# Ten normalisations: ACT writes the odd row tiles, VectorE the even ones

## The diff under test

VectorE writes tiles 0, 2, 4 and 6, ACT tiles 1, 3, 5 and 7. Where VectorE subtracts the mean and multiplies by the inverse deviation, ACT computes scale times row plus offset in one activation, with the offset, minus mean times inverse deviation, written by one new VectorE instruction. The semaphore that counted the tiles becomes one for the even and one for the odd ones; others tell ACT that the scales, the offset and its own first pass are there.

```diff
@@ -151,10 +151,13 @@
         rstd = st.sb("rstd", [P, NT])
         scale = st.sb("scale", [P, NT])
         tmp = st.sb("tmp", [P, NT])
+        offset = st.sb("offset", [P, NT])
         rows = keep if keep is not None else u if norm == "ln" and not both else st.sb("rows", [P, NT, D])
         wcol = st.sb("wcol", [P, DC])
         weight_in, var_ready, root_ready = st.sem("weight_in"), st.sem("var_ready"), st.sem("root_ready")
-        rows_ready, turned, hi_ready = st.sem("rows_ready"), st.sem("turned"), st.sem("hi_ready")
+        even_ready, odd_ready, u_ready = st.sem("even_ready"), st.sem("odd_ready"), st.sem("u_ready")
+        scales_ready, offset_ready = st.sem("scales_ready"), st.sem("offset_ready")
+        turned, hi_ready = st.sem("turned"), st.sem("hi_ready")
         made = st.sem("made")
         block = st.block()
         mean, var = mv[:, :, 0], mv[:, :, 1]
@@ -182,7 +185,7 @@
                 settle(dve)
                 nc.vector.scalar_tensor_tensor(tmp[:, :], tmp[:, :], -0.5, root[:, 0, :], ALU.mult, ALU.mult)
                 settle(dve)
-                nc.vector.scalar_tensor_tensor(dst[:, :], tmp[:, :], 1.5, dst[:, :], ALU.add, ALU.mult)
+                nc.vector.scalar_tensor_tensor(dst[:, :], tmp[:, :], 1.5, dst[:, :], ALU.add, ALU.mult).then_inc(scales_ready, 1)
                 settle(dve)
 
             for t in range(NT):
@@ -202,6 +205,8 @@
                 nc.vector.tensor_scalar(root[:, 0, :], var, eps, None, ALU.add).then_inc(var_ready, 1)
             dve.wait_ge(root_ready, 1)
             inverse_root(rstd)
+            if norm == "ln":
+                nc.vector.scalar_tensor_tensor(offset[:, :], mean, -1.0, rstd[:, :], ALU.mult, ALU.mult).then_inc(offset_ready, 1)
             if both:
 
                 nc.vector.tensor_tensor(tmp[:, :], var, rstd[:, :], ALU.mult)
@@ -209,22 +214,22 @@
                 nc.vector.tensor_tensor(tmp[:, :], tmp[:, :], rstd[:, :], ALU.mult)
                 settle(dve)
                 nc.vector.tensor_scalar(root[:, 0, :], tmp[:, :], rms_eps, None, ALU.add).then_inc(var_ready, 1)
-                for t in range(NT):
+                for t in range(0, NT, 2):
                     nc.vector.tensor_scalar(u[:, t, :], src[:, t, :], mv[:, t, 0:1], rstd[:, t:t + 1],
                                             ALU.subtract, ALU.mult)
                 dve.wait_ge(root_ready, 2)
                 inverse_root(scale)
-                for t in range(NT):
+                for t in range(0, NT, 2):
                     nc.vector.tensor_scalar(rows[:, t, :], u[:, t, :], scale[:, t:t + 1], None,
-                                            ALU.mult).then_inc(rows_ready, 1)
+                                            ALU.mult).then_inc(even_ready, 1)
             else:
-                for t in range(NT):
+                for t in range(0, NT, 2):
                     if norm == "rms":
                         nc.vector.tensor_scalar(rows[:, t, :], src[:, t, :], rstd[:, t:t + 1], None,
-                                                ALU.mult).then_inc(rows_ready, 1)
+                                                ALU.mult).then_inc(even_ready, 1)
                     else:
                         nc.vector.tensor_scalar(rows[:, t, :], src[:, t, :], mv[:, t, 0:1], rstd[:, t:t + 1],
-                                                ALU.subtract, ALU.mult).then_inc(rows_ready, 1)
+                                                ALU.subtract, ALU.mult).then_inc(even_ready, 1)
             if weight_dram is not None:
                 dve.wait_ge(weight_in, 16 * DC)
             for b in range(BATCH):
@@ -237,9 +242,28 @@
 
         @block.scalar
         def _(act):
-            for n in range(2 if both else 1):
-                act.wait_ge(var_ready, n + 1)
+            act.wait_ge(var_ready, 1)
+            nc.scalar.activation(root[:, 1, :], root[:, 0, :], ACT.Sqrt).then_inc(root_ready, 1)
+            if both:
+                act.wait_ge(var_ready, 2)
                 nc.scalar.activation(root[:, 1, :], root[:, 0, :], ACT.Sqrt).then_inc(root_ready, 1)
+                act.wait_ge(offset_ready, 1)
+                for t in range(1, NT, 2):
+                    nc.scalar.activation(u[:, t, :], src[:, t, :], ACT.Identity, bias=offset[:, t:t + 1],
+                                         scale=rstd[:, t:t + 1]).then_inc(u_ready, 1)
+                act.wait_ge(scales_ready, 2)
+                act.wait_ge(u_ready, NT // 2)
+                for t in range(1, NT, 2):
+                    nc.scalar.activation(rows[:, t, :], u[:, t, :], ACT.Identity, scale=scale[:, t:t + 1]).then_inc(odd_ready, 1)
+            elif norm == "rms":
+                act.wait_ge(scales_ready, 1)
+                for t in range(1, NT, 2):
+                    nc.scalar.activation(rows[:, t, :], src[:, t, :], ACT.Identity, scale=rstd[:, t:t + 1]).then_inc(odd_ready, 1)
+            else:
+                act.wait_ge(offset_ready, 1)
+                for t in range(1, NT, 2):
+                    nc.scalar.activation(rows[:, t, :], src[:, t, :], ACT.Identity, bias=offset[:, t:t + 1],
+                                         scale=rstd[:, t:t + 1]).then_inc(odd_ready, 1)
             if weight_dram is not None:
                 act.wait_ge(weight_in, 16 * DC)
             for b in range(BATCH):
@@ -257,7 +281,7 @@
                     for j in range(TPB):
                         t = TPB * b + j
                         if c == 0:
-                            pe.wait_ge(rows_ready, t + 1)
+                            pe.wait_ge(odd_ready if t % 2 else even_ready, t // 2 + 1)
                         last = nc.tensor.transpose(ps[:, DC * b + c, j * P:(j + 1) * P],
                                                    rows[:, t, c * P:(c + 1) * P], core.ident[:, :])
                     last.then_inc(turned, 1)
```

## The program it belongs to

```python
def _layernorm(x, eps=1e-05):
    return (x - mean(x)) / sqrt(var(x) + eps)
def rmsnorm(x, w):
    return x * rsqrt(mean(square(x)) + EPS) * w

x = x + A(_layernorm(x))
x = x + F(_layernorm(x))      # F: attn = attention(rmsnorm(h, norm1_w)); h = h + attn
x = x + B(_layernorm(x))      #    out = h + moe(rmsnorm(h, norm2_w))
x = x + F(_layernorm(x))
x = x + C(_layernorm(x))
x = x + G(_layernorm(x))
x = x + D(_layernorm(x))
x = x + G(_layernorm(x))
```

## Baseline

| what | value |
|---|---|
| median of 3 runs | 2379.5 us (2373.73 to 2384.2) |
| profiled execution, its time | 2379.26 us |
| its span | 2377.2 us |
| TensorE (PE) busy | 1970.2 us, 83% |
| weight load (PEld) busy | 1603.5 us, 67% |
| VectorE (DVE) busy | 1333.8 us, 56% |
| ScalarE (ACT) busy | 1080.6 us, 45% |
| GpSimd (POOL) busy | 743.0 us, 31% |
| mean granted clock of TensorE | 0.907 of full speed |

### Its profile

How to read it: one execution, slowest core, us unless ns; L and a number is a source line. 1 busy time by engine, 2 the same in 40 slices (tenths; PEclk the granted TensorE clock), 3 DMA queues, 4 the chain that set the end, 5 groups by cost and what they waited for, 6 DMA issues and landing times. The chain is left out here.

```text
span 2377.2 us, 36492 instructions
## 1 busy us (share of the span) xinstructions
PE 1970.2 (83%) x11757; PEld 1603.5 (67%) x11757; DVE 1333.8 (56%) x3404; ACT 1080.6 (45%) x2806; POOL 743.0 (31%) x829
## 2 busy tenths in 40 slices
PE   2689998696788679999599499999999579888956
PEld 1568887596576557888499388888887456666643
DVE  6767776323455567777511456566664456665643
ACT  1245554221354235555222377777774226565631
POOL 0344443232344245444123000000003134445531
PEclk9689999798799689999799799999999779999977
DMA  0200000795122200000299200000000023233211
GB/s 26 97 1 1 1 1 1 269 335 190 35 60 53 92 31 1 1 1 1 94 315 331 72 14 14 13 13 13 22 1 27 25 44 54 64 66 71 53 39 42
DMA packets 108241, 153.70 MB, mean 65 GB/s; under 512 B 13422, under 2 KB 65940, under 8 KB 107572
## 3 DMA queue, kind: packets, MB, share of 16 engines
q1 hardware_dynamic: 101492, 137.60, 19.7%
q0 software_dynamic: 4416, 12.06, 1.3%
q10 hardware_dynamic: 2176, 2.10, 0.3%
HBM read 118.76 MB, written 19.20 MB: 58 GB/s over the span
## 5 line engine op out<-in xcount | busy, mean ns | idle before, releaser
L1981 POOL TENSOR_TENSOR pt_lo<-grown,pt_hi 128x512 fp32r<-128x512 f32 (+1 forms) x192 | 191.4, 1007 | 291.4 <-ACT pt_hi L2050 290.5
L2151 DVE TENSOR_REDUCE shift<-ps 128x1 f32<-128x256 f32 (+3 forms) x384 | 170.1, 449 | 183.3 <-PE ps L2287 182.8
L851 POOL TENSOR_TENSOR prob<-prob,share 128x128 f32<-128x128 f32 (+3 forms) x256 | 184.4, 720 | 270.8 <-DVE share L905 269.9
L946 ACT ACTIVATE pt_hi<-ps 128x128 fp32r<-128x128 f32 (+3 forms) x256 | 112.1, 438 | 217.9 <-PE ps L1000 217.5
L898 DVE TENSOR_REDUCE shift<-ps 128x1 f32<-128x128 f32 (+3 forms) x256 | 125.0, 488 | 128.7 <-PE ps L992 123.3
L990 PE MATMUL ps<-kt,qt 128*128 128x128 f32 (+3 forms) x512 | 185.2, 444 | 0.2 <-ACT prob L937 0.2
L2307 PE MATMUL ps<-queries_in,keys_in 128*128 128x256 f32 (+3 forms) x384 | 151.4, 394 | 31.9 <-DMA queries_in<-m_lo 31.9
L1542 PE MATMUL ps<-xt,up 128*128 128x128 f32 x1472 | 175.3, 278 | 0.1
L1542 PEld LDWEIGHTS ps<-xt,up 128*128 128x128 f32 x1472 | 171.6, 195 | 0.5 <-issue 0.4
L2282 PE MATMUL ps<-keys_in,queries_in 128*128 128x256 f32 (+3 forms) x384 | 142.2, 373 | 28.3 <-DVE shift L2151 14.2
L2559 POOL TENSOR_TENSOR prob<-prob,share 128x512 f32<-128x512 f32 x32 | 35.8, 1118 | 405.6 <-DVE share L2712 405.6
(11 more groups left out here) (479 smaller groups left out, 5575.6 us busy)
## 6 DMA issues: line engine op xcount, KB each, us to landing
up<-in_L_ffn_w SPq DMA_DIRECT2D x92, 512.0 KB, 6.0
dn<-in_L_ffn_w SPq DMA_DIRECT2D x46, 512.0 KB, 5.0
outs<-o SPq DMA_DIRECT2D x24, 240.0 KB, 2.4
wq<-in_L_ffn_wq SPq DMA_DIRECT2D x2, 2048.0 KB
wo<-in_L_ffn_wo SPq DMA_DIRECT2D x2, 2048.0 KB, 15.8
given<-rows SPq DMA_DIRECT2D x4, 1024.0 KB
queries_in<-u SPq DMA_DIRECT2D x16, 256.0 KB
queries_in<-u SPq DMA_DIRECT2D x8, 512.0 KB
```

The source lines that it names most:

```text
L851: nc.gpsimd.tensor_tensor(prob[:, d, 0:keys(n)], prob[:, d, 0:keys(n)], share[:, d, :].to_broadcast([P, keys(n)]), ALU.mult).then_inc(p_no ...
L1981: G.tensor_tensor(pt_lo[halves(n)], grown[:, n % TPB, 0:queries_of(tile(n)[2])], pt_hi[halves(n)].bitcast(F32), ALU.subtract).then_inc(pt_ ...
L2151: V.tensor_reduce(shift[:, g % 2, n % GROUP:n % GROUP + 1], ps[:, SB + s_use(n) % 2, 0:keys], axis=AX, op=ALU.max, negate=True).then_inc(s ...
```

## Timing with the edit

New time over old: 0.9962, so close to no change.

The changed kernel takes 2369.45 us (median of 11 runs, 2367.74 to 2374.12) against 2379.2 us before (11 runs): ratio 0.9962, 95% interval 0.995 to 0.9973. That is 9.75 us less between the medians and about 9 us by the ratio. The profiled execution took 2369.45 us.

A forecast was written before the change was run, and what follows sets the result against it. Normalisation was taken as an uncovered chain across engines, so savings there come off the span: 0.9 - 0.2 + 2.2 + 4 = 6.9 us of 2379.5, giving 2372.6. Predicted 2373 us, range 2364 to 2381.

The forecast's parts named there:

- the narrow layers: Two narrow-attention layers, GpSimd's casts overlapping the tiles: TensorE's end over 2 us earlier, counted as 2 us each, 4 us.
- the RMS normalisations: Two RMS normalisations, 0.27 us tiles, VectorE's low halves staying the limit: a loss of about 0.1 us each.
- the plain layers: State-space, segment-memory and two routed layers: fourth tile and TensorE's end earlier, about 0.25 us each, 0.9 us together.
- Nothing covers a normalisation: All normalisations: a chain across engines that nothing else covers, so time leaving the chain comes off the span.
- about one tile behind the casts: Narrow-attention layers: with ACT taking four tiles, VectorE finishes its own about one tile after GpSimd's casts.
- The reserve kept back: Narrow-attention layers: low halves may run into the casts, so 2 us each counted instead of over 2 us.
- Both steps: Normalisation passing eight tiles twice: halving the first pass brings the second scale 1.3 us forward; 1.1 us, twice, 2.2 us.
- the 0.4 to 0.5 us estimated: One ACT tile: halfway between 0.21 us for 8 columns and 0.60 us for 512, plus something for operands per row.
- the 0.3 us forecast: Plain layer normalisations: two engines bring the fourth tile some 0.3 us earlier, and TensorE's end with it.
- The way to the other side: All ten normalisations: 0.6 us ACT tile holds evictions back 0.6 us, low halves still wait for GpSimd; 2386 us.

## Looking back

### Why the prediction was right, and which of its terms were off

The prediction was 2373 us, 2364 to 2381, with a sum of 6.9 us saved; measured are 2369.45 us and, in the ten normalisations of the trace, 8.66 us saved. The range also holds no change at all, so a time inside it says little; the terms say more. Two of them were too small (the narrow layers by 1.0 us, the RMS normalisations by 0.8 us, with the wrong sign), and the plain layers' was too large by 0.3 us, which hid part of that. Added up as stated, four times 0.25 us is 1.0, not 0.9. Some 0.8 us of the 8.66 came with a higher granted clock of TensorE, which the prediction did not foresee: an estimate, from each stretch with a raised clock against its like without.

The main cause: in layers B and D GpSimd's casts hold up VectorE's tile writes, and ACT's share is not held up. Eight tiles took VectorE 5.55 us there against 2.67 us in plain layers; in the changed kernel VectorE's four take 2.82 us and ACT's four 2.08 us, the same as ACT takes where nothing runs beside it. The two stretches end 2.42 and 2.56 us earlier, 4.98 of the 8.66 us. With the casts in the kernel before merely held until the tiles were written, the eight tiles took 2.68 us and the last low half came 2.47 us earlier in B with no help from ACT; with the casts held in both kernels, sharing brought the last low half forward by only 0.33 us there, where the granted clock was higher too (0.59 of full speed against 0.50), and by 0.09 in D, where it was the same. With the sharing in B and D alone the kernel took 2370.5 us, with it everywhere else 2374.23 us, and the kernel before, in 30 runs, 2379.83 us.

Point by point:

- *Nothing covers a normalisation, so what leaves its chain comes off the span.* Held. In B the layer's next work starts 0.28 us after the last low half in both kernels. The trace's stretches lost 8.66 us and the span 9.7; the runs' ratio of 0.9962 (0.995 to 0.9973) is 6.4 to 11.9 us.
- *Narrow layers, 2 us each.* Mechanism right, term too small: 2.42 and 2.56 us. D's is the larger with a mean granted clock of 0.53 over its transposes, where B had 0.50. VectorE was to be about one tile behind the casts; two of its four tiles met them, 1.13 and 1.12 us instead of 0.41. The reserve kept back, low halves running into the casts, did not arise: two low halves beside the casts took 1.27 us together. The Trainium skill (GPSIMD Engine Reference, section "Key points") names the VectorE instructions that contend with GpSimd: those in a two-port performance mode and those with two inputs in SBUF. The trace agrees as far as it goes: the low half, with one input in PSUM, kept its 0.69 us; no row shows which mode the tile writes run in.
- *Both steps, 1.1 us each.* Held: 1.30 and 1.17 us. Halving the first pass (2.66 to 1.38 us) brought the second scale forward, and the second pass started 1.2 us earlier relative to the first statistics.
- *Plain layer normalisations, 0.25 us each.* Too large. Measured are 0.07, 0.26, 0.18 and 0.07 us, and in the two larger ones TensorE's granted clock rose before the transposes had ended (a mean of 0.55 and 0.53 of full speed over them, against 0.50 in each before). Where it did not differ, in A and the last G, sharing gave 0.07 us: the tile on ACT takes 0.587 us, not the 0.4 to 0.5 us estimated, and the next follows 0.50 us later, so the fourth tile is written only 0.07 us earlier than by VectorE alone, not the 0.3 us forecast. The Trainium skill (ScalarE: Activation LUTs, "What ACT_TABLE_LOAD costs") gives 186 ns plus 0.833 ns per column and some 93 ns more for each operand per row, from which an estimate for 256 columns is 585 ns with two such operands and 492 ns with one. The trace agrees: 587 and 494 ns.
- *RMS normalisations, a loss of 0.1 us each.* The sign was wrong: 0.32 and 0.31 us gained. ACT's tile with a scale alone takes 0.494 us and the next follows 0.405 us later, so ACT was done with its four 7.1 us after the first statistics, before the 7.23 us at which the first eviction used to start. That is 0.13 us; the rest came with the granted clock, which rose before the transposes had ended (a mean of 0.58 and 0.55 of full speed over them, against 0.50 in each before). With the sharing everywhere but in B and D it was 0.50 over them, and the same two gained 0.13 and 0.12 us; in the kernel before with late casts, which shares nothing but had 0.55 and 0.56 there, they gained 0.19 us each.
- *The way to the other side: ACT's tile takes 0.6 us and holds the evictions back 0.6 us.* The tile does take 0.587 us, but in the plain layers the first eviction slipped by only 0.26 us, and each later bank still ends with TensorE, so the last low half was not late.

What stays open: with the sharing in B and D alone the kernel gained some 8 to 9 us although its normalisations gave 4.79. Its interval still holds 4.8. In the traces layer C's work between its own normalisation and the next took 501.1 us there and 501.3 in the changed kernel, against 504.3 before. It was short, 500.8 to 501.3 us, in all three kernels that share the tiles in B and D, and long, 504.2 to 505.8 us, in all three that don't. With one trace of each kernel that may be chance, or some 3 us of the gain may come by way of C's clock; whether it comes with the change or with the run was not tried.

### What to carry to other kernels

Before splitting work between engines, look for the same instruction at two durations in different layers: the layer where it is slow shows who disturbs it, and an engine that is not disturbed there can be worth far more than in the other layers (here 2.42 us against 0.07). On a chain that TensorE already paces, two engines writing its inputs gained 0.07 us; time a tile on the second engine with all its operands per row before counting on it. Holding the disturbing engine by one wait tells contention from mere load in one trace.

### What the runs showed of the hardware that was not expected

The contention is particular to the instruction. Beside the same casts VectorE's tile write (scalars per row, SBUF to SBUF) took up to 1.1 us instead of 0.4, while its low-half instruction took its usual 0.69 us and ACT's tile write its usual time. In B of the kernel before, four of the eight tile writes took 1.12 us and the other four 0.40 to 0.42, one slow write for each of the four casts. GpSimd's casts lost little: 4.20 us for four beside the eight tiles, 4.00 us when they ran after them. In the kernel before:

```profile
L226 DVE TENSOR_SCALAR u<-x,mv,rstd x8: 396/767/1122, 595.2 to 600.4; 128x256 f32<-128x256 f32 x8
```

Some 38 us into layer C's work TensorE's granted clock fell, for the same work, in one trace and not in the other. Stretches of 4 us of the kernel before (busy us and count of PE, PEld, DVE, ACT, POOL, then the granted clock, DMA share and GB/s):

```profile
1382.00:1386.00 4.00, 3.43 (x24) 2.66 (x22) 2.02 (x8) 3.45 (x15) 0.61 (x1) 1.00 0.00 0
1386.00:1390.00 4.00, 3.66 (x20) 3.33 (x20) 1.60 (x6) 1.80 (x6) 0.43 (x1) 0.63 0.02 4
```

and of the changed kernel, the same place in the layer:

```profile
1376.10:1380.10 4.00, 3.18 (x22) 2.42 (x20) 1.78 (x8) 3.69 (x16) 0.85 (x1) 1.00 0.00 0
1380.10:1384.10 4.00, 3.90 (x32) 3.59 (x33) 2.29 (x7) 2.21 (x9) 0.19 (x1) 1.00 0.01 4
```

Just ahead of it TensorE was busy 3.43 of 4 us where the clock then fell to a mean of 0.63, most of it at 1.2 GHz, and 3.18 of 4 where it stayed at 2.4 GHz; what made the difference is not shown. The layer has other short falls too, after this one three more in the kernel before and two in the changed one. This one is in three of the six traces (the kernel before, that with its casts late, and that shared everywhere but in B and D), and their layer C took 504.2 to 505.8 us against 500.8 to 501.3 us in the others. These three are the kernels in which VectorE writes all eight tiles in B and D, so one trace of each can't tell the run from the change. A difference of 3 us between single traces of this program is no measure of a change until the stretch itself is read.
